# Another queue for the stacking transfers of later query tiles, and another order of GpSimd's work around the third scaling

### What does this kernel compute?

```python
def ref(x, context, ...):                    # x: 8 x 512 x 320, context: 8 x 512 x 192, 20 heads of 16
    h1 = ln(x, n1_g, n1_b)
    x = attn(h1, h1, q1, k1, v1, o1_w, o1_b, heads) + x
    h2 = ln(x, n2_g, n2_b)
    x = attn(h2, context, q2, k2, v2, o2_w, o2_b, heads) + x
    h3 = ln(x, n3_g, n3_b)
    a, g = split(h3 @ ff_w1 + ff_b1, 2, axis=-1)     # 2 x 1280 columns
    return a * gelu(g) @ ff_w2 + ff_b2 + x
# attn: softmax((x @ wq) (ctx @ wk)^T / 4) (ctx @ wv) by head, then @ wo + bo; everything in float32
```

### What does the change do?

For the two halves of new queries of the cross-attention, SyncE issues all nine stacking transfers: those of tile A at slot 11 of the phase, of B at slot 14, of C at slot 15 (before, GpSimd issued the rest of A and all of B and C, ahead of `add_bias`). At the third scaling, GpSimd rounds the fifth part of `wa` (`wa_round(4)`) ahead of `outputs_by_dma(2)`, not behind it. Nothing that is computed changes.

```diff
-SP_AT = {"stack A": 11, "gather": 13, "spread": 19}
+SP_AT = {"stack A": 11, "stack B": 14, "stack C": 15, "gather": 13, "spread": 19}
@@ GpSimd
         for q in range(PHASES):
+            if q == 2:
+                wa_round(4)
             outputs_by_dma(q)
             if q == 1:
                 wa_round(0)
                 wa_round(1)
             if q == 2:
-                for k in (4, 5):
-                    wa_round(k)
-                    wa_rest(k)
+                wa_rest(4)
+                wa_round(5)
+                wa_rest(5)
             if q == 3:
                 break
             norm(1 + q)
             normalize(1 + q)
             features_lo(1 + q)
-            if q < 2:
-                stack(pool, f"q{q}A", 0, (1,))
-                stack(pool, f"q{q}B", 0)
-                stack(pool, f"q{q}C", 0)
             add_bias(1 + q)
@@ SyncE
             if maxima_group(i):
                 place_max(maxima_group(i))
-            if p in (1, 2) and l == SP_AT["stack A"]:
-                stack(sp, f"q{p - 1}A", 0, (0,))
+            for w in "ABC":
+                if p in (1, 2) and l == SP_AT["stack " + w]:
+                    stack(sp, f"q{p - 1}{w}", 0)
             if l == SP_AT["gather"]:
                 gather(p)
             if l == SP_AT["spread"]:
                 spread(p)
```

### Where does the old version spend its time?

One profiled execution on the slowest core, in us unless ns is written; L12 is line 12 of the kernel. 1 busy time (PEld: TensorE's weight loads), 2 busy tenths in 40 slices (PEclk: granted clock), 3 DMA queues, 4 the chain that ended last, 5 costly groups with the idle time before them and its releaser, 6 DMA issues.

```text
span 263.4 us, 6573 instructions; the slowest of 8 cores (258.9 to 263.4 us)
## 1 busy us (share of the span) xinstructions
PE 231.8 (88%) x1895; PEld 170.5 (65%) x1895; DVE 171.1 (65%) x327; ACT 151.6 (58%) x301; POOL 106.9 (41%) x115
## 2 busy tenths in 40 slices
PE   0096999899999989999989999978998997999995
PEld 0084867556556647555557655644675997999994
DVE  6775356968889887878796788899401468331212
ACT  8365323758877576777656778645668455213221
POOL 7445598000001134501422999695010349432322
PEclk9997999869999999999799999997999999999999
DMA  5999760400020014340003554203050000010001
GB/s 142 257 339 327 261 235 16 106 3 21 25 70 2 3 28 150 118 115 33 1 24 100 174 149 135 86 23 125 24 164 5 0 2 1 0 52 0 4 1 50
DMA packets 12697, 22.21 MB, mean 84 GB/s; under 512 B 3656, under 2 KB 7192, under 8 KB 12664
## 3 DMA queue, kind: packets, MB, share of 16 engines
q1 hardware_dynamic: 11848, 19.57, 24.3%
q0 software_dynamic: 816, 2.23, 2.6%
HBM read 12.08 MB, written 1.74 MB: 52 GB/s over the span
## 4 chain that ended last, share of the span: by engine, by line
PE 77%; DVE 8%; issue 6%; DMA 3%; ACT 3%; POOL 1%; DVEq 0%; SPq 0%; ACTq 0%; POOLq 0%
PE ps L547 16%; PE ps L579 14%; PE ps L678 12%; PE ps L313 12%; PE ps L560 9%; PE ps L735 7%; DMA craw<-ctx_t 3%; DVE nm L983 2%; PE ps L592 2%; PE ps L518 2%; PE ps L600 1%; PE ps L496 1%; PE ps L503 1%; PE ps L608 1%; DVE h L963 1%
## 5 line engine op out<-in xcount | busy, mean ns | idle before, releaser
L983 DVE TENSOR_REDUCE nm<-ps 128x1 f32<-128x512 f32 x160 | 101.5, 682 | 18.8 <-PE ps L547 18.3
L810 ACT ACTIVATE pr<-ps 128x512 f32<-128x512 f32 x160 | 87.0, 597 | 33.1 <-PE ps L560 31.5
L547 PE MATMUL ps<-ks,qs 63*128 63x512 f32 x160 | 64.7, 468 | 3.4 <-DVE nm L983 2.5
L560 PE MATMUL ps<-qs,ks 64*128 64x256 f32 x320 | 66.6, 318 | 0.6 <-ACT pr L810 0.5
L560 PEld LDWEIGHTS ps<-qs,ks 64*128 64x128 f32 x320 | 45.8, 193 | 6.6 <-issue 5.3
L547 PEld LDWEIGHTS ps<-ks,qs 63*128 63x128 f32 x160 | 27.9, 192 | 28.3 <-issue 27.1
L579 PE MATMUL ps<-pr,v 128*17 128x256 f32 x640 | 44.7, 400 | 0.7 <-ACT pr L810 0.7
L678 PE MATMUL ps<-h,wah 128*128 128x256 f32 x200 | 37.6, 281 | 0.4 <-ACT gate L898 0.4
L678 PEld LDWEIGHTS ps<-h,wah 128*128 128x128 f32 x200 | 30.3, 188 | 1.4 <-issue 0.8
L1194 POOL TENSOR_TENSOR ot<-ot,rsb 128x256 f32<-128x256 f32 x4 | 3.0, 738 | 57.2 <-DMA rsb<-inverses 57.2
L1261 POOL TENSOR_TENSOR u<-u 128x256 fp32r<-128x256 f32 x20 | 17.7, 902 | 19.6 <-ACT u L906 19.5
(11 more groups left out here) (126 smaller groups left out, 345.4 us busy)
## 6 DMA issues: line engine op xcount, KB each, us to landing
war<-wa SPq DMA_DIRECT2D x6, 640.0 KB, 4.3
wbr<-wb SPq DMA_DIRECT2D x2, 800.0 KB, 5.0
outs<-onraw SPq DMA_DIRECT2D x8, 128.0 KB, 2.3
qs<-sq POOLq DMA_DIRECT2D x8, 128.0 KB, 2.5
wqk1r<-wqk SPq DMA_DIRECT2D x3, 320.0 KB, 10.3
qs<-sq SPq DMA_DIRECT2D x7, 128.0 KB, 2.4
ks<-sq_v SPq DMA_DIRECT2D x3, 256.0 KB, 5.3
ks<-sq_pr SPq DMA_DIRECT2D x3, 256.0 KB, 3.2
```

What stands on the lines that cost most here:

```text
L547: nc.tensor.matmul(ps[:, turn_bank("smax", i, qt), :], qs[rows_of(h, STACK), h // 2, toks], keys_of(p)[0][rows_of(h, STACK), h // 2, :], s ...
L560: ins = nc.tensor.matmul(ps[:, scores_bank(i, pair), (kt % 2) * HALF:(kt % 2) * HALF + HALF], keys_of(p)[0][rows_of(h, ROWS), h // 2, kt * ...
L810: nc.scalar.activation(pr_pairs[pair][:, i % ring, :, :].rearrange("p k n -> p (k n)"), ps[:, scores_bank(i, pair), :], ACT.Exp, scale=SCA ...
L983: nc.vector.tensor_reduce(nm[:, G % 2, qt, row:row + 1], ps[:, turn_bank("smax", i, qt), :], AX_X, ALU.max, negate=True).then_inc(smax_use ...
```

### How long did it take before?

| | |
|---|---|
| time, median of 3 runs | 266.37 us (265.89 to 267.01) |
| the profiled execution's own time | 265.49 us |
| its span on the slowest core | 263.4 us (all cores: 258.9 to 263.4 us) |
| TensorE matmul busy | 231.8 us, 88% |
| VectorE busy | 171.1 us, 65% |
| ScalarE busy | 151.6 us, 58% |
| GpSimd busy | 106.9 us, 41% |
| DMA queues, share of 16 engines | hardware 24.3%, software 2.6% |
| chain that ended last | TensorE 77%, VectorE 8%, issue 6%, DMA 3%, ScalarE 3%, GpSimd 1% |

### Did it help?

Run time went up by 1.8%.

| | kernel before | changed kernel |
|---|---|---|
| time, median | 266.19 us (5 runs) | 270.31 us (runs of 269.29 to 271.54, and one of 285.3) |
| ratio, 95% interval | | 1.0179 (1.0133 to 1.0225) |
| profiled execution's time | 265.49 us | 269.29 us |
| span, slowest core and mean of the 8 | 263.4 and 262.0 us | 267.2 and 265.1 us |

The account below looks back on a forecast made before the run. The prediction took TensorE to bound the kernel where the change acts, with GpSimd off the path. The sum on TensorE's path was 0, give or take 0.5 us, giving 266.2 us, between 265.0 and 267.6 us.

Parts of the forecast that it names:

- its two entries among TensorE's waits: Over the whole span TensorE waits for GpSimd only twice, 0.8 us and 0.2 us.
- the bound: Third and fourth phase: TensorE near full, GpSimd not on the path; shortening GpSimd's queue gives back at most 1.0 us.
- The step that failed: SyncE's queue: the six transfers of B and C, about 3.6 us, delay two later loads; the delay fits into slack.
- 3.6 us of issuing for B and C: SyncE's queue: six stacking transfers, at about 0.6 us each (1.21 us for two).
- the load of the fifth weight part: SyncE's load at 155.92 us goes out near 159.5 us, lands near 164 us; rounding ends near 165 us.
- the load of `rsb`: SyncE's load at 156.47 us, also behind the six transfers of B and C, about 3.6 us of issuing.
- The strongest way to slower: Fifth part lands late, scaling slips over 2 us, ScalarE waits, TensorE runs dry: 268.5 us; slower given 0.15.
- The scaling: Began at 164.50 us before; now 0 to 1 us later, within the 2.05 us until ScalarE's rounding ended.
- GpSimd's weight work: After the third phase's norm it starts up to 6.85 us earlier; much of this is lost again.

### Why was the prediction wrong: the placement of the maxima was missing from the list of what stands behind the transfers?

I had forecast 266.2 us (265.0 to 267.6 us), no change; it is 270.3 us, 1.8% slower. The main cause: the six transfers now stand ahead of a 4 KB transfer of row maxima on SyncE, and TensorE waits for that one; with the six issued behind it the kernel took 263.65 us.

**Where the kernel is bound.** The forecast said that TensorE is near full in this stretch and that GpSimd can give back at most 1.0 us, its two entries among TensorE's waits. TensorE does set the end there, but the bound was too narrow: it read only the waits that name GpSimd. GpSimd also held up VectorE, and TensorE waited for VectorE. With the rounding moved and nothing else, the kernel took 262.15 us, 1.05% less than before, and TensorE's longest wait for a maximum fell from 1.8 to 0.4 us on six of the cores; a higher granted clock from 170 to 190 us came with it. Two rows of the kernel before showed it: VectorE's instruction on 128x2 numbers took 2.65 us instead of 0.17 us, until GpSimd's 2.92 us subtraction ended.

**What stands behind the six transfers on SyncE. The step that failed, and the main cause.** The forecast took 3.6 us of issuing for B and C (3.85 us measured at the stall that cost most) and asked which instructions behind them are delayed. It named two, the load of the fifth weight part and the load of `rsb`. It left out the instruction that stood ahead of both, the placement of the row maxima of slot 17, for which the next group's scores wait. Before, it went out at 155.34 us and the scores started at 158.00 us: 2.66 us for something that took 1.91 us from issue to scores where no weights were in flight. At most 0.75 us of slack met a delay of 2 us and more. TensorE's wait for placements rose from 0.14 to 2.79 us in the mean of the cores, with 2.74 us in one piece on the slowest. With B issued just behind this placement and C one slot later, and nothing else different, the wait was 0.15 us and the time 263.65 us, 0.5% below the kernel before. So the position of the six transfers accounts for the loss against the kernel before, and it buried the gain of the moved rounding. The 0.5% between that kernel and the one with the rounding moved alone (262.15 us) is of the size of the third piece below, 0.9 us.

**Order and traffic.** Two things delay the placement. One is SyncE's order: near 118 us, where no weights are in flight, each core of the changed kernel waits 0.6 to 1.1 us, and this wait is gone when GpSimd issues the six. The other was not in the forecast at all, the data ahead of the placement on the DMA engines: 640 KB of weights, and now the 576 KB of B and C with it. With B and C issued at the same moments by GpSimd, the placement left SyncE as early as before and still took 4.5 to 5.7 us to serve the scores (5.55 us on the slowest core); the kernel took 267.64 us, 1.1% more than before. With the 640 KB loaded one slot earlier and SyncE's order unchanged, it took 1.9 us on every core, and the kernel 266.6 us, 0.5% more than before. Either cause alone is enough for a stall, so taking one away does not remove it. How much each is worth in the changed kernel differs by core: on the slowest, the scores started 3.25 us after the matmul ahead of them (157.57 and 160.82 us; 0.02 us before), of which 1.4 us is the longer way of the placement (3.32 against 1.91 us) and the rest its later issue; on six of the cores the way was 2.4 us or less, and the later issue is nearly all of it. The Trainium skill, "DMA: Bandwidth & Descriptors", section "Issuing engines are not separate DMA queues", says that transfers run on the same 16 DMA engines and interleave, whoever issues them; by that rule another issuing queue cannot take the data out of the way. The run with GpSimd's late issue agrees with it (5.55 us).

**The clock behind the stall.** The forecast had no term for it. In the changed kernel five of eight cores show a granted clock below 1.00 from 157 to 170 us; with the rounding moved alone, none. The windows of that stretch (us, TensorE busy, clock, DMA share, GB/s), changed kernel, core 4:

```profile
157.00:170.00 13.00, 9.83 (x75) 0.87 0.59 182
```

and with the weights loaded early, core 0:

```profile
157.00:170.00 13.00, 11.78 (x114) 1.00 0.58 166
```

On core 4 the clock was at full level through the wait of 2.74 us (1.00 from 150 to 160.8 us) and lower behind it (0.67 from 160.8 to 166 us): 16 matmuls took 1.91 us against 1.06 us, and from the release to the next transposition of maxima it took 4.78 us (160.82 to 165.60 us) against 3.27 us (160.92 to 164.19 us), so the stall cost 1.5 us once more. The Trainium skill, "TensorE: Matmul & The Clock Gate", section "What's actually happening", has two levels, 1.2 and 2.4 GHz; the pair 1.91 and 1.06 us, near a factor of two, fits it. Over the eight kernels that were profiled, a granted clock below 1.00 from 157 to 170 us is seen on nine of nine cores with a wait for the placement of 2.0 to 2.9 us, on eight of 16 with one of 1.3 to 1.9 us, on three of 12 with one of 0.4 to 0.8 us, and on two of the 27 others. That the wait brings the lower level is what these counts suggest, and is not proven. Nor is the clock a loss of the changed kernel as a whole: from 170 to 190 us all eight cores of the kernel before are below 1.00 (0.83 or 0.91) and three of the changed kernel are at 1.00, and the mean granted clock of the whole span is 0.970 before and 0.975 after. The lower level came earlier, and part of what it cost behind the stall came back there.

**The strongest way to slower.** The forecast named a late scaling of the stored outputs, with ScalarE waiting for it, for 268.5 us. The scaling began at 164.85 us against 164.50 us before, as forecast (0 to 1 us later), and TensorE's wait for ScalarE did not grow. GpSimd's weight work did start earlier (142.48 against 150.25 us), and as forecast that was lost: it then waited 6.34 us for the fourth part of the weights. The side was named, the path was another, and the size was too small.

**A third piece.** With no transfers to issue, GpSimd starts `add_bias` 98.9 us into the program while VectorE still makes the last part of the layer norm's output. GpSimd's timeline, then VectorE's, in the changed kernel:

```profile
98.92 1.89 POOL L1187 TENSOR_TENSOR xs<-xs,bias_sb 128x320 f32<-128x320 f32 x2
```

```profile
99.00 1.08 DVE L970 TENSOR_TENSOR h<-whole,h 64x256 fp32r<-64x256 f32 x1
```

and VectorE's in the kernel before:

```profile
100.84 0.42 DVE L970 TENSOR_TENSOR h<-whole,h 64x256 fp32r<-64x256 f32 x1
```

TensorE waits 0.9 us in all for this, on every core of every kernel that took the transfers from GpSimd's old place, and on none that left them. Freeing GpSimd made this work of VectorE slower.

**The sum, as measured.** The mean span of the cores rose by 3.2 us (262.0 to 265.1 us). TensorE's waits rose by 2.0 us in all: +2.65 us for placements, +0.9 us for VectorE's 64x256 subtraction, -1.1 us for the maxima (2.2 to 1.1 us), and -0.4 us for others, in the first 50 us, ahead of what the change touches. TensorE's busy time rose by 1.1 us (231.5 to 232.7 us), which goes with the slower matmuls behind the stall; what else is in it is open. On the slowest core the span rose by 3.8 us.

**Left open.** With six more transfers of 128 bytes from SyncE ahead of the placement in each of two phases, and nothing moved, the kernel took 268.37 us, 1.4% more than before, though TensorE waited only 0.41 us for placements. The waits do not explain that time, so a cost of more transfers on this queue that shows in no wait is not ruled out.

### What carries over to other kernels?

When transfers move to an in-order queue, list every instruction behind them up to the next idle stretch, with its issue time and the time at which its reader needs it. The smallest one may be the one without slack: here 4 KB, not the 640 KB. Then ask what is in flight on the DMA engines ahead of it, since a small transfer also waits for data that other queues issued. And read GpSimd's long instructions against VectorE's durations, not against TensorE's waits: the instruction that took fifteen times its usual time here was held up, though no view of waits listed it.

### What did the runs show of the hardware that I had not expected?

- A VectorE instruction on 128x2 numbers took 2.65 us while GpSimd subtracted 128x1280, and 0.17 us otherwise; one on 64x256 took 1.08 us beside GpSimd's `add_bias`, and 0.42 us without. The Trainium skill, "SBUF — State Buffer", section "Who interferes with whom", says that a VectorE instruction with two SBUF inputs contends with a GpSimd instruction that reads SBUF, as the one on 64x256 has them. It also says that a `tensor_scalar` in a 2-port mode contends with GpSimd, and that whichever comes second blocks for the whole of the other's instruction. The one on 128x2 started second (173.94 against 173.65 us) and ended 0.02 us after GpSimd's (176.59 and 176.57 us), which agrees; that it ran in such a mode is not shown.
- The same 4 KB transfer took 1.91, 3.32 and 5.55 us from issue to its reader, on the slowest cores of three kernels, by what was in flight ahead of it: B and C alone, the weights and then B and C, and the same data with the transfer issued 2.5 us earlier.
- SyncE's issue of one transfer took 0.3 to 0.4 us for 128 bytes of one partition and 0.64 to 0.76 us in the mean of the six of B and C (3.85 and 4.57 us for six).
- A granted clock below 1.00 behind a single wait of TensorE was seen on nine of nine cores with a wait of 2.0 to 2.9 us, but on three of 12 with one of 0.4 to 0.8 us; where it was read, it cost 1.5 us.
